# Values products ahead of the max pass product of their step, and a new order of the max pass items

## The diff under test

In each step the values burst now comes between the transposed product and the max pass product; it came after both, and after the projections of the next layer or sequence where a step has them. In the non-causal layer, and for the first key block of the causal ones, bursts that came one step after their last exponential's step for an even key block now come two after. The max pass items get a fixed order, in which runs of items of one partition half stand around the steps with a burst; before, halves alternated from item to item. The number of products is the same.

```diff
-LOWER_FIRST, UPPER_FIRST = ([0], [2], [1], [3]), ([2], [0], [3], [1])
+LOWER_FIRST = ([0], [2], [1], [3])
+S_WHOLE = [(0, [2]), (0, [3]), (1, [2]), (0, [0]), (1, [3]), (0, [1]), (1, [0]), (1, [1]),
+           (2, [2]), (2, [3]), (3, [2]), (2, [0]), (3, [3]), (2, [1]), (3, [0]), (3, [1])]
+S_CAUSAL = [(3, [2]), (3, [3]), (2, [2]), (3, [0]), (2, [3]), (3, [1]), (2, [0]), (2, [1]),
+            (1, [2, 3]), (0, [2, 3]), (1, [0, 1]), (0, [0, 1])]
 ST_ITEMS = [[(t, js) for t in range(2 if c["causal"] else NT) for js in LOWER_FIRST]
             + [(t, js) for t in range(2, NT) for js in ([0, 1], [2, 3]) if c["causal"]] for c in LAYERS]
-S_ITEMS = [[(NT - 1 - t if c["causal"] else t, js) for t in range(2 if c["causal"] else NT) for js in UPPER_FIRST]
-           + [(NT - 1 - t, js) for t in range(2, NT) for js in ([2, 3], [0, 1]) if c["causal"]] for c in LAYERS]
+S_ITEMS = [S_CAUSAL if c["causal"] else S_WHOLE for c in LAYERS]
...
+def values_at(L, kt):
+
+    return min(kt_end(L, kt) + (1 if kt % 2 else 2), NI[L] - 1)
...
                     for i in range(NI[L]):
                         score_t(L, b, g, i)
+                        if prev and i == 1:
+                            values(*prev, NT - 1)
+                        for kt in range(NT - 1):
+                            if i == values_at(L, kt):
+                                values(L, b, g, kt)
                         for unit_ahead, k in score_passes(L, b, g, i):
                             score(*unit_ahead, k)
                         if prep:
                             at = PE_PREP[LAYERS[prep[0]]["rope"] is not None]
                             if i in at:
                                 prep_pe(*prep, at[i])
-                        if prev and i == 1:
-                            values(*prev, NT - 1)
-                        for kt in range(NT - 1):
-                            if i == min(kt_end(L, kt) + 1, NI[L] - 1):
-                                values(L, b, g, kt)
```

## The computation

```python
energy = jnp.einsum('bqhd,bkhd->bhqk', q, k) * scale      # float32
scores = jnp.where(causal_mask, -jnp.inf, energy)          # layers 1 to 3 only; layer 0 attends to all
attn = jax.nn.softmax(scores, axis=-1)
out = jnp.einsum('bhqk,bkhd->bqhd', attn, v)
```

## Baseline

| | |
|---|---|
| time, median of 3 runs | 1264.69 us (1263.67 to 1274.38) |
| the profiled execution: time, span | 1262.06 us, 1260.2 us |
| TensorE busy (matmuls) | 1022.7 us, 81% |
| VectorE busy | 839.4 us, 67% |
| ScalarE busy | 677.1 us, 54% |
| exponentials, `PT` from a bank | 832 instructions, 429.6 us busy, 303.3 us idle before them |
| max pass products (line 2336) | 1024 instructions, 306.3 us busy |
| transposed products (line 2361) | 1024 instructions, 287.0 us busy |
| values products (line 2375) | 2048 instructions, 232.3 us busy |
| chain of work that ended last | TensorE 47%, VectorE 23%, issue 11%, ScalarE 9% |

### One profiled run, no edit

One profiled execution on the slowest core, in us unless ns is written; L12 is line 12 of the kernel. 1 busy time (PEld: TensorE's weight loads), 2 busy tenths in 40 slices (PEclk: granted clock), 3 DMA queues, 4 the chain that ended last, 5 costly groups with the idle time before them and its releaser, 6 DMA issues.

```text
span 1260.2 us, 25528 instructions
## 1 busy us (share of the span) xinstructions
PE 1022.7 (81%) x8024; PEld 478.4 (38%) x8024; DVE 839.4 (67%) x2567; ACT 677.1 (54%) x1361; POOL 404.4 (32%) x675
## 2 busy tenths in 40 slices
PE   3478887788688688879999999887788777889886
PEld 1322222222165555324434433333455433334345
DVE  6977887778345256767888788773323556678756
ACT  2227767665643242546666667655454354677653
POOL 6613242213404331533323332335124344322111
PEclk7659999988988798779999999997899877999899
DMA  5114343420111222312121411111122321111001
GB/s 152 64 37 160 110 151 102 153 68 24 44 47 51 59 82 79 94 43 90 63 68 62 162 47 47 53 34 50 41 86 73 99 69 38 61 47 47 2 2 34
DMA packets 85629, 88.10 MB, mean 70 GB/s; under 512 B 13101, under 2 KB 72205, under 8 KB 85305
## 3 DMA queue, kind: packets, MB, share of 16 engines
q1 hardware_dynamic: 69149, 71.90, 18.0%
q0 software_dynamic: 4160, 8.53, 2.3%
q10 hardware_dynamic: 12187, 6.05, 1.7%
HBM read 45.41 MB, written 40.11 MB: 68 GB/s over the span
## 4 chain that ended last, share of the span: by engine, by line
PE 47%; DVE 23%; issue 11%; ACT 9%; DVEq 4%; another core or an unknown queue 3%; POOL 2%; POOLq 1%; DMA 1%; ACTq 0%; SPq 0%
PE bank L2375 10%; PE bank L2361 7%; DVE masked_scores L1773 6%; DVE M L1776 5%; PE bank L2345 5%; PE bank L2336 4%; ACT PT L1371 4%; PE bank L2311 3%; PE bank L2588 3%; PE bank L2610 3%; PE bank L2584 2%; DVE ST L1539 2%; DVE N L1559 1%; PE bank L2182 1%
## 5 line engine op out<-in xcount | busy, mean ns | idle before, releaser
L1371 ACT ACTIVATE PT<-bank 128x512 f32<-128x512 f32 (+2 forms) x832 | 429.6, 545 | 303.3 <-PE bank L2361 264.1
L2336 PE MATMUL bank<-KS,QS 61*128 61x512 bf16 (+3 forms) x1024 | 306.3, 352 | 28.2 <-DVE M L1776 14.2
L1776 DVE TENSOR_REDUCE M<-bank 128x1 f32<-128x512 f32 (+1 forms) x448 | 262.6, 627 | 80.9 <-PE bank L2336 74.7
L2361 PE MATMUL bank<-QS,KS 64*128 64x512 bf16 (+3 forms) x1024 | 287.0, 339 | 28.7 <-ACT PT L1371 21.4
L1773 DVE CUSTOM_DVE_ANT_0 masked_scores<-bank,maskw 128x384 bf16<-128x384 f32 (+1 forms) x384 | 225.3, 621 | 82.7 <-PE bank L2336 66.4
L2375 PE MATMUL bank<-PT,VA 128*32 128x512 f32 (+3 forms) x2048 | 232.3, 529 | 7.3 <-ACT PT L1371 5.8
L2345 PE MATMUL bank<-half_ident,half_mask 64*128 64x64 bf16 (+1 forms) x1536 | 159.2, 218 | 54.2 <-ACT PT L1371 22.4
L2345 PEld LDWEIGHTS bank<-half_ident,half_mask 64*128 64x128 bf16 x1536 | 76.1, 97 | 245.5 <-ACT PT L1371 139.5
L2361 PEld LDWEIGHTS bank<-QS,KS 64*128 64x128 bf16 x1024 | 89.4, 99 | 117.4 <-ACT PT L1371 84.7
L2336 PEld LDWEIGHTS bank<-KS,QS 61*128 61x128 bf16 x1024 | 89.0, 100 | 69.1 <-DVE M L1776 43.2
L886 POOL TENSOR_TENSOR RSTD<-MS,neg_half 128x4 f32<-128x4 f32 x40 | 42.2, 1056 | 201.2 <-DVE MS L1605 89.0
(11 more groups left out here) (307 smaller groups left out, 1488.5 us busy)
## 6 DMA issues: line engine op xcount, KB each, us to landing
QS<-scr_q SPq DMA_DIRECT2D x128, 96.0 KB
slots_x<-XSB SPq DMA_DIRECT2D x32, 256.0 KB, 2.6
scr_q<-PQ SPq DMA_DIRECT2D x16, 384.0 KB
KS<-scr_k SPq DMA_DIRECT2D x64, 96.0 KB
XSB<-slots_x SPq DMA_DIRECT2D x92, 64.0 KB
slots_y<-YSB ACTq DMA_DIRECT2D x20, 256.0 KB
scr_q<-PQ SPq DMA_DIRECT2D x16, 256.0 KB
MW<-in_m_w SPq DMA_DIRECT2D x9, 392.0 KB
```

What stands on the lines that cost most here:

```text
L1371: a.activation(PT[kt % 2][:, js[0]:js[-1] + 1, q0:T], tiles(bank[st_bank(L, g, i)][:, 0:w * len(js)], len(js)), ACT.Exp, scale=c["scale"]) ...
L1776: v.tensor_reduce(M[g % 2][:, t * GH + js[0]:t * GH + js[-1] + 1], tiles(src[:, 0:kl * len(js)], len(js)), AX_X, ALU.max, negate=True).the ...
L2336: r = mm(to[:, n * kl:(n + 1) * kl], QS[rows_of(j, ROWS_SHIFT), q_slot(g, j), t * P:(t + 1) * P], KS[rows_of(j, ROWS_SHIFT), kv_slot(L, g, ...
L2361: r = mm(to[:, n * w:(n + 1) * w], KS[rows_of(j), kv_slot(L, g, j), kt * P:(kt + 1) * P], QS[rows_of(j), q_slot(g, j), T - w:T], start=not ...
```

## Expected

The prediction took no engine as the limit alone, with in-order TensorE feeding ScalarE and VectorE. Filled waits saving 8 to 10 us, against about 6 us of added turns, gave a gain of about 3 us: 1262 us, range 1241 to 1283.

## Measured

Change in run time: +3.1%.

The changed kernel took 1307.78 us (median of 10 runs, 1298.10 to 1322.72) against 1264.96 us before: 1.031 times the time, 95% interval 1.027 to 1.036. It is 3.1% slower, some 40 us. The profiled execution after has a span of 1299.1 us at a mean granted clock of 0.886; before it was 1260.2 us at 0.892.

What follows compares the result with a forecast made beforehand.

Steps and rivals of the forecast that it cites:

- no engine is the limit alone where the change acts: Where the bursts move: in-order TensorE feeds ScalarE and VectorE in turn, so a wait for one holds back the other.
- waits for VectorE ahead of bursts, 62.9 us: Max pass products waiting for VectorE: 88 waits, about 16 to 21 us fillable by bursts, half counted as 8 to 10 saved.
- a lost partner costs one turn of about 0.2 us per burst: Transposed and max pass products around each of 256 bursts: 0.21 us for a same-half product, 54 us of TensorE at most.
- only about 6 us of these turns lie on the path: Across all bursts: added turns cost time only where TensorE is the limit; narrower causal products and slack leave about 6 us.
- The strongest other way: Causal layers, 192 of the bursts: TensorE bounds them throughout, they pay half of 40 us, giving about 1285 us.

## Review

### Why the prediction was wrong

The main cause of the 3.1% is the lost partner: with a burst of full-height values products between a transposed product and a max pass product, or with both of them in one partition half, the two no longer run side by side, and TensorE takes a turn more, in the causal layers on the path wherever TensorE was the limit. Two pairs of kernels that differ in one edit each show it. From the change with the old item order to the same with the burst ahead of both products, the time went from 1.035 to 1.011 times that of before. With the bursts behind and one step later, it was 1.027 with products of one half in a burst's step and 1.004 with opposite halves (each against the kernel before on its own chip). Giving each product a partner across the step's end, with the burst still between, and removing a wait that this made, brought fourteen causal units at full clock from 153.42 us back to 149.79 (149.10 before). It is not the whole of the 3.1%: with the bursts moved and every partner kept, 1.1 to 1.4% remained, some 10 us of it in layer 0, the non-causal one, and how this divides between the place of the bursts, their later step and the clock is not shown.

- That no engine is the limit alone where the change acts: wrong for the first two of the four causal units of a sequence. In the first, TensorE was busy for 11.41 of 11.66 us, and it grew by 0.80 us. In the third VectorE was busy for 8.60 of 9.09 us, and it did not grow (9.10 us).
- That waits for VectorE ahead of bursts, 62.9 us, would yield 8 to 10 us: the term was mis-read. Those rows are of the weight load, and their time is largely covered by products. The weight load at 313.20 us in the kernel before, with 0.41 us of waiting, starts when the product before it has just ended, so TensorE had no gap there:

```profile
312.83 0.38 PE L2361 MATMUL bank<-QS,KS 64*128 64x512 bf16 x1
...
313.21 0.39 PE L2336 MATMUL bank<-KS,QS 61*128 61x512 bf16 x1
```

  The products' own rows show 36.5 us of waits for VectorE before and 31.5 after: 5 us less, not 8 to 10.
- That a lost partner costs one turn of about 0.2 us per burst: right where TensorE is the limit. A causal unit that starts a sequence grew from 11.66 to 12.46 us, 0.80 us for four bursts. The Trainium skill, in "TensorEngine Tiling (Array Packing)", section Tiling Modes, says that tiles work independently and that a change of the tiling mode drains the engine. The timeline agrees as far as it goes: products of two halves start within 0.06 us of each other, and behind a burst at 126.09 us, modelled to last 1.06 us, the next product starts at 127.10 us, 0.05 us before that end.
- That only about 6 us of these turns lie on the path: this is the step that failed. In the profiled executions the causal layers grew by 23.07 us, from 536.21 to 559.28, the fourteen units at full clock by 4.32 us of it. The later step of the bursts alone, with every pair kept, accounts for 6.78 us in the causal layers and 1.63 us in the fourteen units; that leaves some 16 us for the lost partners and the bursts' place, an estimate from one execution of each kernel. There was no slack to take up these turns in the units that TensorE bounds.
- The later step of even blocks' bursts got no term. Alone it made the kernel 0.4% slower (0.1 to 0.7). In the non-causal layer it takes away work that lay beside a normalization on ScalarE. In the kernel before, a burst was under way during it and TensorE waited 0.93 us:

```profile
124.95 1.07 PE L2375 MATMUL bank<-PT,VA 128*32 128x512 f32 x8
126.95 0.39 PE L2361 MATMUL bank<-QS,KS 64*128 64x512 bf16 x1 [0.93 <-ACT PT L1371]
```

  In the change TensorE stood still for 2.48 us; the timeline there:

```profile
130.10 1.65 ACT L1417 ACTIVATE N<-SHARED,LNB,LRSTD 128x128 f32<-128x128 f32 x4 [0.97 <-POOL LNB L1012]
...
132.29 0.60 PE L2369 MATMUL bank<-QS,KS 64*128 64x512 bf16 x1 [2.48 <-ACT PT L1379]
```

- The granted clock got no term either. The windows of the change before and after that stop show it (PE busy first, clock third from the end):

```profile
124.00:130.00 6.00, 4.41 (x29) 1.25 (x27) 5.78 (x18) 3.26 (x6) 2.17 (x7) 1.00 0.22 66
132.00:142.00 10.00, 9.46 (x36) 2.49 (x36) 3.42 (x7) 3.34 (x7) 1.10 (x1) 0.50 0.42 145
```

From full speed (2.4 GHz) the clock fell to half (1.2 GHz) for 10 us, and a burst in it took 1.93 us instead of 1.06. The Trainium skill, in "TensorE: Matmul & The Clock Gate", section The HAM clock gate, has it that "the default state is throttled, and activity releases the throttle"; the fall beside a stop agrees with it. With the bursts back behind the max pass product, though, a stop of 2.10 us at the same place was followed by ten microseconds at 1.00. Layer 0, from its first unit's copy of the row maxima to that of its last, went from 238.94 us at a mean clock of 0.93 to 252.40 us at 0.91.

How the 40 us divide is known only roughly. The two profiled executions are 38.9 us apart, at mean clocks of 0.892 and 0.886: 23.07 us lie in the causal layers, 13.46 in layer 0, and the rest outside both. Layer 0's share can't be put down to the lost partners: with the bursts behind, it took 244.68 us with partners and 243.10 us without, and with the bursts ahead of both products, partners kept, it took 249.65 us. Executions of before and after at one mean clock of 0.886 took 1269.84 to 1277.46 us (four, on two chips) and 1300.93 us (one): 23 to 31 us apart. The rest goes with the lower clock of most executions of the changed kernel (0.861 to 0.886; before, 0.879 to 0.898), which may itself follow from its stops. That the lost partners lengthen the stretches at half clock is argued, not shown; where the clock falls differs between kernels in ways that these runs don't explain.

The strongest other way, causal layers bound by TensorE throughout that pay half of 40 us, came close in size for these layers (20 us against 23.07) and gave 1285 us, though TensorE bounds only some of their units. It left out layer 0, the later step and the clock, and the range ended at 1283 us.

### What to carry to other kernels

Where products of opposite row halves run as pairs, write down the halves of the half-height products between two full-height operations, in program order, and count the turns: neighbours in opposite halves share one, neighbours in the same half do not. Here products of two halves started together at 127.10 us, and the next one of a half already taken 0.23 us later. Moving the burst by one place put the max pass product of a step next to the following transposed product instead of its own: counted in program order, ten products between two bursts that make five pairs with the bursts behind then need six turns. With the max pass product last in its step, an order of items that fits it restored the pairs. Price waits from the rows of the products, not from those of the weight loads, whose idle time often lies under products that are running. Look for the limit unit by unit, not in an average: where TensorE was busy 98% of a unit (11.41 of 11.66 us) the added turns were paid in full, and where it was busy 90% (8.22 of 9.09 us) beside VectorE at 95%, nothing was. And ask what a new stop does to the clock.

### What the runs showed of the hardware that was not expected

A weight load row can show a wait of 0.85 us for another engine while the array is busy for all of it. And stops of similar length did not have the same effect on the clock: one of 2.48 us in the changed kernel was followed by 10 us at 0.50, one of 2.10 us at the same point of the program with the bursts back behind by 10 us at 1.00, and one of 2.10 us in the kernel with the later step alone by a fall to 0.51 over 7 us.
